# Local layers: feed forward's first matrix in two rounded parts and three fp32r products

## The chip, the cores and the metric

The kernel runs on one core of one Trainium2 chip. The metric is the device time of one execution in microseconds, the median of several runs. The engines are TensorE (PE, with its weight loads as PEld), VectorE (DVE), ScalarE (ACT), GpSimd (POOL) and SyncE (SP). Each works through its own queue in order, and they wait for each other by semaphores. All order in this kernel is written out by hand.

## What is computed

A stack of four blocks on x of 16 sequences of 256 tokens with 128 channels, each block followed by a residual and a layer norm. The second block, the local layers, is the one that matters here: six layers of windowed attention and a gated feed forward.

```python
for i in range(6):                                   # layers
    x = attn_layer(shift_tokens(x), Wqkv[i], qs[i], ks[i], Wo[i]) + x
    x = ffn_layer(shift_tokens(x), g[i], bln[i], W1[i], b1[i], W2[i], b2[i]) + x

def ffn_layer(x, g, bln, W1, b1, W2, b2):
    mu = x.mean(-1, keepdims=True)
    var = ((x - mu) ** 2).mean(-1, keepdims=True)
    xn = (x - mu) / jnp.sqrt(var + 1e-05) * g + bln
    hg = xn @ W1 + b1                                # W1: 128 x 682
    a, gate = jnp.split(hg, 2, -1)
    return a * jax.nn.gelu(gate, approximate=False) @ W2 + b2
```

`attn_layer` projects to 16 heads of 64 (Wqkv, 128 x 3072), normalises queries and keys per head, rotates them, attends within windows of 32 tokens and the window before, and projects back with Wo.

## The kernel before

The program has four stages: relative attention (the first 950 us or so), the local layers, a causal attention and a mixture of experts. The local layers work on one sequence of 256 tokens per pass, so that there are 6 x 16 = 96 passes, written as loops with the passes at a change of layer unrolled.

A pass of sequence n has four slots, j = 0 to 3; a slot is one tile of 128 tokens with half of the heads. The work is software-pipelined: in slot j TensorE projects the queries and keys that are four slots ahead (`project_qk`, `project_v`), turns the normalised and rotated ones two slots ahead (`turn_qk`, waiting for `qk_done`), turns the outputs of the current slot and the probabilities of the next one (`turn_outputs` L1579, `turn_probs` L1593), makes scores (`scores`, L1612), multiplies by Wo (`through_wo`, L1631) and by the values (`outputs`, L1641). The feed forward of the sequence before, f = n - 1, is spread over these slots: `turn_xn` (L1652) at the end of slot 1, `first_gates` in slot 2 behind the projections, `last_gate_and_value` in slot 2 behind the scores, `first_values` in slot 3 behind the projections, and `ffn_output` (L1681) in slot 0 of the next pass. Each of the first three is one call of `through_w1` (L1658), which multiplies a pair of the six chunks of W1 (128, 128 and 85 columns, twice) by the turned, normalised x (`xnT`, 128 x 256) into one bank of PSUM. An fp32 matmul stands in the trace as two passes, an fp32r one as one.

From the projection on the path is: ScalarE squares (L1798), VectorE multiplies by cosines and sines (L1943 to L1945) and sums the squares, and GpSimd adds the rotated terms (L1416), takes the reciprocal root by a power (L1420) and multiplies (L1427). These three are `normalise_rows`, once a slot. GpSimd also makes the layer norm's deviations in slot 0 (`deviations`, L1433 to L1438), splits the next x into a rounded part and the rest in slot 1 (`split_x`, L1444 and L1447), and at a change of layer makes the low parts of the new Wqkv (`low_part`, L1410):

```python
for s in range(SEQ):
    if front:
        normalise_rows(n + 1, s, n - 1 if ffn and s == 0 else None)
    if last_front and s == 0:
        layer_gains(l + 1)
    if x_follows and s == 1:
        split_x(n + 2)
```

ScalarE scales x by the deviations (`scale_x`, L1832, slot 1), copies the turned result with gain and bias to `xnT` (`turned_xn`, L1837, slot 1, ahead of the exponentials of slot 2), and applies the gelu to the gates (`gated`, L1843, slot 2, behind the values). The semaphore `xnT_done` tells TensorE that `xnT` is there; `w1_ld` that W1 has landed; `w_low` counts the low parts, six a layer, for TensorE and for ScalarE's load of the next Wqkv. SyncE issues the loads of W1 in the second pass of a layer, and the shifted copies of x and of the values in every pass.

Of the kernel before, what the change touches and what calls it, by code (L numbers as in the profile page):

```python
# [131 lines left out]
def build_program(nc, T, out):  # L132
    ctx = ExitStack()
    with ctx:
# [106 lines left out]
        with ExitStack() as st:  # L241
# [42 lines left out]
            ev_wr, tabs = sem("a_ev_wr"), sem("a_tabs")  # L284
# [6 lines left out]
            ROW, EXT, PRODUCT, PP, CHAIN = 2, 3, 4, 5, 6  # L291
            E_HIGH, E_LOW, EK_MASKED, EK_HIGH, EK_LOW = 6, 7, 8, 9, 11

            x_copied, queries_ok = sem("a_x_copied"), sem("a_queries_ok")
            far = sem("a_far")
# [6 lines left out]
            with nc.Block() as block:  # L302
                @block.sync
                def _(sp):
# [6 lines left out]
                    for name, t in (("L0_attn_Ek", 1), ("L0_attn_Eq", 2)):  # L311
# [12 lines left out]
                    sp.dma_start(tab_ext.rearrange("t d r -> d t r"), ext[:, 0:2, :]).then_inc(tabs, 16)  # L324
                    sp.wait_ge(tabs, 16)
                    sp.dma_start(ek_row, bass.AP(tab_ext, HD * NREX + KREV,
                                                 [[0, P // HD], [NREX, HD], [1, KJ]])).then_inc(tabs, 16)
                    sp.dma_start(eq_tab[:, :], bass.AP(tab_ext, 0, [[1, LB], [NREX, HD], [1, TABW]])).then_inc(tabs, 16)
                    sp.wait_ge(tabs, 16 * 3)
# [3 lines left out]
                def _(act):  # L333
# [6 lines left out]
                    for t in range(LT):  # L340
                        act.dma_start(e_col[:, t:t + 1], bass.AP(T["L0_attn_Eq"].tensor, t * (NREL - 1) * HD,
                                                                 [[0, P // HD], [1, HD], [1, 1]]),
                                      allow_slow_non_contiguous=True).then_inc(far, 16)
                        row = (1 - t) * (NREL - 1)
                        act.dma_start(ev_far[:, t, :], T["L0_attn_Ev"][row:row + 1, :].broadcast_to((P, HD))
                                      ).then_inc(far, 16)
# [8 lines left out]
                def _(pool):  # L355
# [11 lines left out]
                    pool.wait_ge(far, 16 * 2 * LT)  # L367
# [7 lines left out]
                    pool.wait_ge(ld_w, 48)  # L375
# [7 lines left out]
                    pool.wait_ge(tabs, 16 * 3)  # L383
# [773 lines left out]
        with ExitStack() as st:  # L1157
# [9 lines left out]
            w1 = sb(st, "b_w1", [P, 2 * FF])  # L1167
            w2 = sb(st, "b_w2", [P, 3, D])
# [55 lines left out]
            masked = sem("b_masked")  # L1224

            N_WA, N_LN, N_W1, N_W2 = 3, 2, 5, 3
            SEQ = 4
# [29 lines left out]
            with nc.Block() as block:  # L1257
# [148 lines left out]
                def _(pool):  # L1406
# [32 lines left out]

                    def split_x(n):  # L1440
# [19 lines left out]
                    def one_pass(l, b, front=True, ffn=True, last_front=False, new_front=False, x_follows=True,  # L1460
                                 last_norm=False):
# [24 lines left out]
                    nc.gpsimd.memset(zero[:, :], 0.0)  # L1486
                    nc.gpsimd.memset(ss_floor[:, :, :, 1], 1e-24).then_inc(filled, 1)
# [11 lines left out]
                    one_pass(0, 1, last_norm=True)  # L1499
                    for l in range(DEPTH - 1):  # L1500
# [5 lines left out]
                        one_pass(l + 1, 1)  # L1506
# [4 lines left out]
                    deviations(DEPTH * B - 1)  # L1511

                @block.tensor
                def _(pe):
# [24 lines left out]
                    def by_high(r, s, i, new_layer):  # L1539
                        hg, ts = s % SEQ // 2, slice(s % 2 * P, s % 2 * P + P)  # L1540
                        if new_layer is not None and s % 2 == 0:

                            pe.wait_ge(w_low, new_layer * 6 + (3 * hg + i + 1))
# [216 lines left out]
                def _(act):  # L1760
                    def load_projections(l):

                        act.wait_ge(w_low, l * 6)
# [1094 lines left out]
```

## Time and profile before

| | |
|---|---|
| median of 3 runs | 5020.37 us (5007.28 to 5029.31) |
| profiled execution | 5004.04 us, span 5002.2 us |
| mean granted TensorE clock | 0.972 of full speed |
| PE busy | 4560.0 us |
| DVE busy | 3696.6 us |
| ACT busy | 3399.6 us |
| POOL busy | 3558.5 us |

The span is the time from the first to the last instruction of the profiled execution. Busy time is the sum over instructions, matmuls are pipelined and their ends are modelled, and so two matmuls that overlap show by their starts how fast they follow each other. L with a number is a line of the kernel before. An idle time in brackets is followed by the instruction that ended it.

### The profile page before, as it was taken

To read this page: it belongs to the slowest core of one execution; us is meant where nothing else is said; L and a number is where in the kernel's file an instruction comes from. 1 tells how busy PE (TensorE), PEld (TensorE's weight loads), DVE (VectorE), ACT (ScalarE), POOL (GpSimd) and SP (SyncE) were. 2 spreads that over 40 slices of the span, in tenths; PEclk is the share of its full clock that TensorE was granted. 3 is DMA by queue.
4 is the path that set the end of the run, shared out by engine and by line. 5 is a ranking of instruction groups with operands and counts; after the bars stand their busy time and mean duration, and the time that the engine had idled before them with its cause. 6 is when DMAs were issued, how large, how long until landed. Compare 5 with 4: busy or idle time off the path is not lost. (4 is left out here: it accounts for less than half of the span.)

```text
span 5002.2 us, 202509 instructions
## 1 busy us (share of the span) xinstructions
PE 4560.0 (91%) x82160; PEld 3754.4 (75%) x82160; DVE 3696.6 (74%) x7406; ACT 3399.6 (68%) x6468; POOL 3558.5 (71%) x2507
## 2 busy tenths in 40 slices
PE   6888888799999999999999999999999997888879
PEld 4777777678887888788877887888877885555557
DVE  4877777788887888778877888788877884555544
ACT  3565565577777777777777777777777774666664
POOL 3334334499999999989999999999999995222212
PEclk8999999999999999999999999999999998999889
DMA  4333333332223222332223222322232221000000
GB/s 119 98 101 112 98 104 105 93 84 69 68 69 88 70 68 69 73 83 69 69 72 85 70 69 70 87 69 70 68 74 70 69 68 40 1 0 0 0 1 18
DMA packets 500471, 338.98 MB, mean 68 GB/s; under 512 B 222559, under 2 KB 489084, under 8 KB 499213
## 3 DMA queue, kind: packets, MB, share of 16 engines
q1 hardware_dynamic: 493566, 320.55, 25.3%
q10 hardware_dynamic: 6544, 13.18, 0.9%
q8 instruction: 280, 4.59, 0.4%
q14 instruction: 81, 0.66, 0.0%
HBM read 60.06 MB, written 54.58 MB: 23 GB/s over the span
## 5 line engine op out<-in xcount | busy, mean ns | idle before, releaser
L1420 POOL TENSOR_TENSOR b_rnorm<-b_ss,neghalf 128x16 f32<-128x16 f32 x384 | 1118.2, 2912 | 25.1 <-DVE b_ss L1956 21.5
L1416 POOL TENSOR_TENSOR b_rot<-b_t 128x1024 f32<-128x1024 f32 x384 | 909.5, 2369 | 75.3 <-DVE b_t L1945 74.6
L1943 DVE TENSOR_TENSOR b_t<-psum,b_cosg 128x1024 f32<-128x1024 f32 x384 | 469.6, 1223 | 426.3 <-ACT b_sq L1798 420.3
L1427 POOL TENSOR_TENSOR b_qk<-b_rot,b_rnorm 128x1024 f32<-128x1024 f32 x384 | 731.0, 1904 | 42.8 <-POOL b_rnorm L1420 2.7
L1544 PE MATMUL psum<-b_w_hi,b_xT_parts 128*128 128x512 f32 x1152 | 528.0, 458 | 28.6 <-issue 19.3
L1798 ACT ACTIVATE b_sq<-psum 128x1024 f32<-128x1024 f32 x384 | 392.1, 1021 | 221.9 <-PE psum L1549 221.5
L1950 DVE TENSOR_REDUCE b_ss_floor<-b_sq 128x16 f32<-128x1024 f32 x384 | 464.3, 1209 | 0.0
L1549 PE MATMUL psum<-b_w_hi,b_xT_parts 128*128 128x512 f32 x1152 | 459.9, 399 | 0.0
L1545 PE MATMUL psum<-b_w_lo,b_xT_parts 128*128 128x512 f32 x1152 | 457.3, 397 | 0.0
L1631 PE MATMUL psum<-shared,b_oT 128*128 128x128 f32 x3072 | 425.2, 281 | 0.8 <-ACT b_oT L1816 0.8
L1533 PE MATMUL psum<-ident,b_qk 128*128 128x128 f32 x3072 | 405.9, 275 | 21.3 <-DVE b_o L1982 15.3
L1533 PEld LDWEIGHTS psum<-ident,b_qk 128*128 128x128 f32 x3072 | 360.0, 142 | 84.9 <-DVE b_o L1982 25.7
L1631 PEld LDWEIGHTS psum<-shared,b_oT 128*128 128x128 f32 x3072 | 380.0, 191 | 27.2 <-issue 1.5
L1821 ACT ACTIVATE b_pr<-b_pr 128x512 f32<-128x512 f32 x384 | 241.6, 629 | 217.0 <-DVE b_pr L1966 197.2
L1982 DVE TENSOR_TENSOR b_o<-psum,b_rs 128x256 f32<-128x256 f32 x768 | 326.2, 425 | 26.5
L1641 PE MATMUL psum<-b_v_win,b_prT 64*32 64x65 f32 x24576 | 336.4, 225 | 3.9 <-issue 3.8
L1612 PE MATMUL psum<-b_kT,b_qTs 64*32 64x64 f32 x24576 | 333.3, 224 | 0.4 <-issue 0.4
L1658 PE MATMUL psum<-b_xnT,b_w 128*128 128x256 f32 (+1 forms) x1152 | 306.2, 388 | 16.8 <-DVE b_hid L2006 2.9
L1612 PEld LDWEIGHTS psum<-b_kT,b_qTs 64*32 64x32 f32 x24576 | 270.6, 105 | 61.5 <-issue 49.4
L1641 PEld LDWEIGHTS psum<-b_v_win,b_prT 64*32 64x32 f32 x24576 | 272.1, 105 | 51.5 <-issue 5.0
L1816 ACT COPY b_oT<-psum 128x512 f32<-128x512 f32 x384 | 232.5, 605 | 112.6 <-PE psum L1579 112.5
L2357 ACT ACTIVATE c_probs<-psum,c_nmax 128x256 f32<-128x256 f32 x512 | 200.9, 482 | 117.5 <-DVE c_nmax L2424 117.2
(271 smaller groups left out, 11545.8 us busy)
## 6 DMA issues: line engine op xcount, KB each, us to landing
b_v_win<-b_v SPq DMA_DIRECT2D x2304, 65.0 KB
keyed<-shared SPq DMA_DIRECT2D x64, 768.0 KB, 4.7
b_v_win<-b_v SPq DMA_DIRECT2D x1152, 32.5 KB
a_logits<-keyed SPq DMA_DIRECT2D x128, 160.0 KB, 3.1
oa<-XR SPq DMA_DIRECT2D x1024, 2.0 KB
xcur<-X SPq DMA_DIRECT2D x111, 128.0 KB, 4.3
shared<-in_L_ffn_Wqkv_dram ACTq DMA_DIRECT2D x6, 1536.0 KB
a_logits<-keyed SPq DMA_DIRECT2D x64, 128.0 KB, 3.0
```

Source lines behind the costliest of these rows:

```text
L1416: nc.gpsimd.tensor_tensor(rot[:, i, :, :], t1[:, i, :, :], t2[:, i, :, :], ALU.add).then_inc(rot_done, 1)
L1420: nc.gpsimd.tensor_tensor(rnorm[:, i, :], ss[:, i, :], neghalf[:, :], ALU.pow).then_inc(rn_done, 1)
L1427: nc.gpsimd.tensor_tensor(qk[:, i, :, :], rot[:, i, :, :], rnorm[:, i, :, None].broadcast_to((P, 16, BD)), ALU.mult).then_inc(qk_done, 1)
L1533: last = nc.tensor.transpose(r[:, p * P:(p + 1) * P], qk[:, s % 2, a * 8 + 2 * p:a * 8 + 2 * p + 2, :].rearrange("p h d -> p (h d)"), iden ...
L1544: nc.tensor.matmul(r, xT_hi[:, ts], w_hi[:, piece(hg, i)], start=True, stop=False)
L1545: nc.tensor.matmul(r, xT_hi[:, ts], w_lo[:, piece(hg, i)], start=False, stop=False)
L1549: return nc.tensor.matmul(r, xT_lo[:, ts], w_hi[:, piece(hg, i)], start=False, stop=True)
L1612: last = nc.tensor.matmul(bank[3 + j][qs, p * 2 * WIN:(p + 1) * 2 * WIN], qTs[at, p, qs], kT[at, p, keys], start=False, stop=(p == 3), ski ...
L1631: last = nc.tensor.matmul(bank_c[:, 0:D], oT[:, p, :], wo[:, 4 * (s % SEQ // 2) + p, :], start=(p == 0), stop=(p == 3))
L1641: last = nc.tensor.matmul(r[qs, p * (BD + 1):(p + 1) * (BD + 1)], prT[at, p, qs], v_win[at, s % NV, c, p, :], start=(p == 0), stop=(p == 3 ...
L1943: nc.vector.tensor_tensor(t14, x4, tab(cosg, slice(0, BD), BD), ALU.mult)
L1950: nc.vector.tensor_reduce(ss_floor[:, t, :, 0], sq[:, :].rearrange("p (h d) -> p h d", d=BD), AX.X, ALU.add).then_inc(ss_done, 1)
```

## The change

W1 and its input are split in two rounded fp32r parts each, a high one and the rest. The product becomes high x high + low x high + high x low, three fp32r products accumulated in PSUM in the place of one fp32 product. W1's parts are made by GpSimd once a layer (`split_w1`, slot 1 of the second pass, behind `split_x`); the high part of x comes from a second ScalarE activation, the low one from a GpSimd subtraction (`split_xn`, ahead of slot 2's `normalise_rows`). TensorE's `first_gates` waits for `xn_split` in the place of `xnT_done`, and at a new layer for `w_low` in the place of `w1_ld`. Two columns of zeros are appended to W1's parts, since chunks of 85 columns become 86. Counters of `w_low` go from six to eight a layer. In the first stage two semaphores are merged into others, so that GpSimd waits for all of one group of loads where it waited for four of them first.

```diff
+            w1_hi, w1_lo = sb(st, "b_w1_hi", [P, 2 * FF + 2], F32R), sb(st, "b_w1_lo", [P, 2 * FF + 2], F32R)
+            xn_parts = sb(st, "b_xn_parts", [P, 2, S], F32R)
...
+                    def split_xn(f):
+                        pool.wait_ge(xnT_done, 2 * f + 2)
+                        nc.gpsimd.tensor_tensor(xn_parts[:, 1, :], xnT[:, :], xn_parts[:, 0, :].bitcast(F32),
+                                                ALU.subtract).then_inc(xn_split, 1)
+
+                    def split_w1(l):
+
+                        both = slice(0, 2 * FF)
+                        pool.wait_ge(w1_ld, (l + 1) * (16 * N_W1))
+                        nc.gpsimd.tensor_tensor(w1_hi[:, both], w1[:, :], ones[:, 0:1].broadcast_to((P, 2 * FF)),
+                                                ALU.mult).then_inc(w_low, 1)
+                        pool.wait_ge(w_low, l * N_LOW + 7)
+                        nc.gpsimd.tensor_tensor(w1_lo[:, both], w1[:, :], w1_hi[:, both].bitcast(F32),
+                                                ALU.subtract).then_inc(w_low, 1)
...
                         for s in range(SEQ):
+                            if ffn and s == 2:
+                                split_xn(n - 1)
                             if front:
                                 normalise_rows(n + 1, s, n - 1 if ffn and s == 0 else None)
...
+                            if new_ffn and s == 1:
+                                split_w1(l)
...
+                    for parts in (w1_hi, w1_lo):
+                        nc.gpsimd.tensor_tensor(parts[:, 2 * FF:], ones[:, 0:2], ones[:, 0:2], ALU.subtract)
...
-                            last = nc.tensor.matmul(ffn_bank[0:w, j * S:(j + 1) * S], w1[:, k:k + w], xnT[:, :],
-                                                    start=(j == 0), stop=(j == 1), skip_group_check=True)
+                            w += w % 2
+                            for i, (weight, part) in enumerate(((w1_hi, 0), (w1_lo, 0), (w1_hi, 1))):
+                                last = nc.tensor.matmul(ffn_bank[0:w, j * S:(j + 1) * S], weight[:, k:k + w],
+                                                        xn_parts[:, part, :], start=(j == 0 and i == 0),
+                                                        stop=(j == 1 and i == 2), skip_group_check=True)
                         last.then_inc(h_full, 1)
 
                     def first_gates(f, new_ffn):
                         if new_ffn is not None:
-                            pe.wait_ge(w1_ld, (new_ffn + 1) * (16 * N_W1))
-                        pe.wait_ge(xnT_done, f + 1)
+                            pe.wait_ge(w_low, (new_ffn + 1) * N_LOW)
+                        pe.wait_ge(xn_split, f + 1)
                         through_w1(3, 4)
...
                         nc.scalar.activation(xnT[:, :], ffn_bank[:, 0:S], ACT.Identity, bias=lnb[:, 0:1],
+                                             scale=lng[:, 0:1]).then_inc(xnT_done, 1)
+                        nc.scalar.activation(xn_parts[:, 0, :], ffn_bank[:, 0:S], ACT.Identity, bias=lnb[:, 0:1],
                                              scale=lng[:, 0:1]).then_inc(xnT_done, 1)
...
-            ev_wr, tabs = sem("a_ev_wr"), sem("a_tabs")
+            ev_wr = sem("a_ev_wr")
...
-                    pool.wait_ge(far, 16 * 2 * LT)
+                    pool.wait_ge(ld_w, 16 * (3 + 2 * LT))
```

## Rows read from the trace of the kernel before

**Rows 1.** The page's busy line: time, share of the span, instructions.
```profile
PE 4560.0 (91%) x82160; PEld 3754.4 (75%) x82160; DVE 3696.6 (74%) x7406; ACT 3399.6 (68%) x6468; POOL 3558.5 (71%) x2507
```

**Rows 2.** L1433 on GpSimd: count, duration in ns, first and last start.
```profile
L1433 POOL TENSOR_TENSOR b_fvar<-b_mv,b_eps x96: 186/195/212, 1045.7 to 4213.3; 128x2 f32<-128x2 f32 x96
```

**Rows 3.** Waits from 1000 to 4200 us: total, times, longest.
```profile
POOL b_rot L1416 <- DVE b_t L1945: 73.4, 88, 1.8
```

**Rows 4.** Timeline of TensorE, one pass: start, duration, engine, line, count [idle before].
```profile
2510.58 0.50 PE L1544 MATMUL psum<-b_w_hi,b_xT_parts 128*128 128x512 f32 x1
...
2517.72 0.44 PE L1652 MATMUL psum<-ident,b_xn 128*128 128x128 f32 x2
...
2520.96 1.02 PE L1658 MATMUL psum<-b_xnT,b_w 128*128 128x256 f32 x4
2522.23 0.66 PE L1579 MATMUL psum<-ident,b_o 128*128 128x128 f32 x4 [0.25 <-ACT b_qTs L1785]
...
2524.47 1.09 PE L1658 MATMUL psum<-b_xnT,b_w 128*85 128x256 f32 x4
2525.40 1.05 PE L1631 MATMUL psum<-shared,b_oT 128*128 128x128 f32 x8
...
2527.17 0.50 PE L1544 MATMUL psum<-b_w_hi,b_xT_parts 128*128 128x512 f32 x1
...
2530.24 1.03 PE L1658 MATMUL psum<-b_xnT,b_w 128*128 128x256 f32 x4
2531.10 0.60 PE L1579 MATMUL psum<-ident,b_o 128*128 128x128 f32 x4
...
2532.86 0.66 PE L1519 MATMUL psum<-ident,b_x_parts 128*128 128x128 f32 x4
...
2535.24 0.47 PE L1544 MATMUL psum<-b_w_hi,b_xT_parts 128*128 128x512 f32 x1
```

**Rows 5.** Timeline of GpSimd, the same pass.
```profile
2507.90 2.36 POOL L1416 TENSOR_TENSOR b_rot<-b_t 128x1024 f32<-128x1024 f32 x1 [1.00 <-DVE b_t L1945]
...
2516.40 2.38 POOL L1416 TENSOR_TENSOR b_rot<-b_t 128x1024 f32<-128x1024 f32 x1
...
2524.34 0.73 POOL L1447 TENSOR_TENSOR b_x_parts<-xcur,b_x_parts 128x256 fp32r<-128x256 f32 x1
2525.03 2.35 POOL L1416 TENSOR_TENSOR b_rot<-b_t 128x1024 f32<-128x1024 f32 x1
...
2532.43 2.37 POOL L1416 TENSOR_TENSOR b_rot<-b_t 128x1024 f32<-128x1024 f32 x1
...
2540.46 2.36 POOL L1416 TENSOR_TENSOR b_rot<-b_t 128x1024 f32<-128x1024 f32 x1 [0.54 <-DVE b_t L1945]
```

**Rows 6.** Timeline of all engines, the same pass, three instructions of ScalarE and VectorE.
```profile
2518.19 0.56 ACT L1837 ACTIVATE b_xnT<-psum,b_lnb,b_lng 128x256 f32<-128x256 f32 x1 [1.70 <-PE psum L1652]
...
2523.54 0.87 ACT L1843 ACTIVATE b_gel<-psum,b_b 128x256 f32<-128x256 f32 x2
...
2531.67 0.68 DVE L1945 TENSOR_TENSOR b_t<-psum,b_sing 128x512 f32<-128x512 f32 x1
```

**Rows 7.** Timeline of TensorE in the first stage, fp32r products of 256 columns.
```profile
319.42 0.27 PE L654 MATMUL psum<-a_k_diag,a_e_parts 128*128 128x256 f32 x1
...
319.77 0.40 PE L650 MATMUL psum<-a_k_diag,a_q_parts 128*128 128x256 f32 x2
```

**Rows 8.** Timeline of TensorE at two changes of layer.
```profile
2048.93 0.66 PE L1652 MATMUL psum<-ident,b_xn 128*128 128x128 f32 x2 [3.57 <-ACT b_xn L1832]
...
2054.69 1.02 PE L1658 MATMUL psum<-b_xnT,b_w 128*128 128x256 f32 x4
...
2587.45 0.66 PE L1652 MATMUL psum<-ident,b_xn 128*128 128x128 f32 x2 [3.84 <-ACT b_xn L1832]
...
2591.95 1.03 PE L1658 MATMUL psum<-b_xnT,b_w 128*128 128x256 f32 x4
```

**Rows 9.** Windows: length, busy PE, PEld, DVE, ACT, POOL, clock, DMA share, GB/s.
```profile
2049.00:2054.00 5.00, 5.00 (x17) 4.30 (x18) 0.75 (x1) 4.13 (x7) 5.00 (x4) 0.50 0.37 91
```

More of the change, by code:

```diff
@@ L291, in build_program @@
             ROW, EXT, PRODUCT, PP, CHAIN = 2, 3, 4, 5, 6
+            TURNED, TABLES = 4, 6
             E_HIGH, E_LOW, EK_MASKED, EK_HIGH, EK_LOW = 6, 7, 8, 9, 11
             x_copied, queries_ok = sem("a_x_copied"), sem("a_queries_ok")
-            far = sem("a_far")
             def window_blocks(mt, hh):
@@ L323, in _ @@
                     sp.wait_ge(made, EXT)
-                    sp.dma_start(tab_ext.rearrange("t d r -> d t r"), ext[:, 0:2, :]).then_inc(tabs, 16)
-                    sp.wait_ge(tabs, 16)
+                    sp.dma_start(tab_ext.rearrange("t d r -> d t r"), ext[:, 0:2, :]).then_inc(ld_e, 16)
+                    sp.wait_ge(ld_e, 16 * TURNED)
                     sp.dma_start(ek_row, bass.AP(tab_ext, HD * NREX + KREV,
-                                                 [[0, P // HD], [NREX, HD], [1, KJ]])).then_inc(tabs, 16)
-                    sp.dma_start(eq_tab[:, :], bass.AP(tab_ext, 0, [[1, LB], [NREX, HD], [1, TABW]])).then_inc(tabs, 16)
-                    sp.wait_ge(tabs, 16 * 3)
+                                                 [[0, P // HD], [NREX, HD], [1, KJ]])).then_inc(ld_e, 16)
+                    sp.dma_start(eq_tab[:, :], bass.AP(tab_ext, 0, [[1, LB], [NREX, HD], [1, TABW]])).then_inc(ld_e, 16)
+                    sp.wait_ge(ld_e, 16 * TABLES)
                     sp.wait_ge(ld_x, 16)
@@ L342, in _ @@
                                                                  [[0, P // HD], [1, HD], [1, 1]]),
-                                      allow_slow_non_contiguous=True).then_inc(far, 16)
+                                      allow_slow_non_contiguous=True).then_inc(ld_w, 16)
                         row = (1 - t) * (NREL - 1)
                         act.dma_start(ev_far[:, t, :], T["L0_attn_Ev"][row:row + 1, :].broadcast_to((P, HD))
-                                      ).then_inc(far, 16)
+                                      ).then_inc(ld_w, 16)
                     act.dma_start(X[:, :, :], x_in).then_inc(ld_x, 16)
@@ L374, in _ @@
                     pool.wait_ge(set_ok, E_LOW)
-                    pool.wait_ge(ld_w, 48)
                     for w, rep in ((wq, wq_rep), (wk, wk_rep)):
@@ L382, in _ @@
                     pool.wait_ge(ld_c, 16 * 6)
-                    pool.wait_ge(tabs, 16 * 3)
+                    pool.wait_ge(ld_e, 16 * TABLES)
                     nc.gpsimd.tensor_tensor(ek_masked, ek_row[:, None, :].broadcast_to((P, 4, KJ)),
@@ L1223, in build_program @@
             gel_done, hid_done = sem("b_gel_done"), sem("b_hid_done")
-            masked = sem("b_masked")
+            masked, xn_split = sem("b_masked"), sem("b_xn_split")
             N_WA, N_LN, N_W1, N_W2 = 3, 2, 5, 3
+            N_LOW = 6 + 2
             SEQ = 4
@@ L1498, in _ @@
                     one_pass(0, 0, ffn=False)
-                    one_pass(0, 1, last_norm=True)
+                    one_pass(0, 1, last_norm=True, new_ffn=True)
                     for l in range(DEPTH - 1):
@@ L1505, in _ @@
                         one_pass(l + 1, 0)
-                        one_pass(l + 1, 1)
+                        one_pass(l + 1, 1, new_ffn=True)
                     with pool.Fori(2, B - 2) as b:
@@ L1511, in _ @@
                     deviations(DEPTH * B - 1)
+                    split_xn(DEPTH * B - 1)
                 @block.tensor
@@ L1541, in by_high @@
                         if new_layer is not None and s % 2 == 0:
-                            pe.wait_ge(w_low, new_layer * 6 + (3 * hg + i + 1))
+                            pe.wait_ge(w_low, new_layer * N_LOW + (3 * hg + i + 1))
                         nc.tensor.matmul(r, xT_hi[:, ts], w_hi[:, piece(hg, i)], start=True, stop=False)
@@ L1761, in load_projections @@
                     def load_projections(l):
-                        act.wait_ge(w_low, l * 6)
+                        act.wait_ge(w_low, l * N_LOW)
                         act.wait_ge(gains, l * 6)
```

2 lines of the change are left out of this document (1 added, 1 removed).

## The prediction

> **What bounds the kernel now.** I read the page's busy line first [rows 1]: TensorE is busy 91% of the span and GpSimd 71%, but these are averages over three stages. The change touches only the middle one, the local layers, where 96 sequences (6 layers of 16) pass through the same loop. The first instruction of GpSimd's deviations marks each pass [rows 2]: 96 of them between 1045.7 and 4213.3 us, so (4213.3 - 1045.7) / 95 = 33.3 us a pass, and that is 3.2 ms of the 5.0. Next I took one ordinary pass from the timelines of TensorE and of GpSimd [rows 4, 5]. Slot 0 of GpSimd's pass begins at 2507.90 and again at 2540.46: a pitch of 32.56 us.
>
> Both engines are nearly full in it. TensorE runs from group to group and waits once, 0.25 us at L1579. GpSimd runs its four slots end to end; only slot 0's rotation waits for VectorE's rotated terms, 1.00 us in one pass and 0.54 in the next (in all, 73.4 us over 88 times [rows 3]). So there are two coupled queues. TensorE's projection of slot j feeds ScalarE's squares, VectorE's terms and then GpSimd's slot j: 2527.17 to 2532.43, 5.26 us for slot 3, and 2535.24 to 2540.46, 5.22 us for slot 0 [rows 4, 5]. GpSimd's result is read by TensorE two slots later. This second half of the loop has several us of slack: slot 1's products are finished before the split of x that ends at 2524.34 + 0.73 = 2525.07, and TensorE reads them only behind the projection of 2527.17. The slack is what keeps TensorE the bound. What I have to find out is whether the change uses it up.
>
> **The products alone.** Before, one pair of chunks is four fp32 passes, 2530.24 to 2531.10, 0.86 us [rows 4]. After, it is six fp32r products of 256 columns. This form is in the trace, in the first stage: four of them in a row, each with its own weights, start between 319.42 and 319.77, three steps in 0.35, so 0.117 us each [rows 7]. Six are 0.70 us, 0.16 less than now. Three pairs a pass give 0.48 us, over 96 passes 46 us, if nothing else moved. (A chunk of 86 columns instead of 85 is taken at nothing: the step is set by the 256 columns and the load together.)
>
> Here a rule of the Trainium skill speaks against the change: "TensorE: Matmul & The Clock Gate", Part 3, "What overlaps and what doesn't", says that a weight load overlaps a running matmul only where the two use different row groups. By it the six loads, all of full height, would stand between the products. The row decides against it: with loads of that height, the step is 0.117 us.
>
> **The new wait, which is the main term.** The first gates no longer wait for xnT but for xn_split, which GpSimd raises in `split_xn`. Its place is ahead of slot 2, that is behind everything in slot 1, the split of the next x included. In this pass that is 2525.03 [rows 5]. TensorE is at the first gates at 2520.96 [rows 4]. The operand itself was ready at 2518.19 + 0.56 = 2518.75 [rows 6], so it waited for nothing there until now. The subtraction is 128x256 with fp32r out, the shape of L1447: 0.73 us [rows 5]. TensorE therefore stops for about 2525.03 + 0.73 - 2520.96 = 4.8 us, and behind it in its queue stand the turned outputs and probabilities, the scores, the last gate, Wo, and then slot 3's projection, on which GpSimd's slot 3 depends. So the wait closes a loop over both engines, and the pass can be no shorter than this loop. Let T be the start of the first gates.
>
> TensorE up to slot 3's projection: first gates 0.70; L1579, L1593 and L1612 together 2531.10 to 2532.86, 1.76; last gate 0.77 (now 2524.47 to 2525.40, 0.93, less 0.16); L1631 and L1641 1.77 (2525.40 to 2527.17) [rows 4]. Sum 5.00. Today it takes 6.21, because ScalarE comes late to the gates (its gelu starts at 2523.54 [rows 6], 1.7 us behind 2520.96 + 0.86). During the stall ScalarE empties its queue, so I take this delay as gone. If it stays, the sum is 1.2 larger.
>
> Slot 3 on GpSimd could start at T + 5.00 + 5.26 = T + 10.3. Slot 0's projection follows at 5.00 + 8.07 (2527.17 to 2535.24) - 0.16 = T + 12.9, and its rotation 5.22 later, at T + 18.1. GpSimd is through slot 3 shortly before (10.3 + 7.5, a slot that waits for its terms: 8.5 less the 1.0 of deviations in slot 0), so T + 18.1 holds. Then come slot 0, 8.50 (2507.90 to 2516.40), slot 1 with the split of x, 8.63 (to 2525.03), the subtraction, 0.73, and a handoff of 0.08, as between VectorE's last term (2531.67 + 0.68 [rows 6]) and 2532.43. Next T: 18.13 + 8.50 + 8.63 + 0.73 + 0.08 = T + 36.07. Against 32.56 this is 3.5 us more a pass. TensorE comes back to the first gates at T + 12.9 + 7.9 + 10.4 = T + 31.2 (slot 0 to slot 1: 2510.58 + 32.56 - 2535.24 = 7.9; slot 1 to the gates: 2520.96 - 2510.58 = 10.4), so it idles 4.9 us in every pass.
>
> **The clock.** The trace has gaps of nearly this length. At layer changes, where the program puts low parts of Wqkv into GpSimd's queue ahead of the deviations, TensorE waits 3.57 and 3.84 us for ScalarE's normalised rows [rows 8]. Just afterwards the granted clock is 0.50, which is 1.2 instead of 2.4 GHz [rows 9]. From L1652 to the first gates takes 2517.72 to 2520.96, 3.24 us, in the ordinary pass [rows 4], and 5.76 and 4.50 us behind those gaps [rows 8]: 2.5 and 1.3 us lost. The same page of the Trainium skill, Part 1, says that the slow clock is the default and that activity lifts it; the trace agrees. Behind a 4.9 us gap in every pass I expect the same, and the work slowed (gates, turns, scores, last gate) is exactly the 5.00 of the loop. I take 1.8 a pass, a bit under the mean of 1.9, because the many small score products may not be bound by the clock. The ends are 1.3 and 2.5.
>
> **Rest.** ScalarE's second activation, 0.56 us [rows 6], stands ahead of slot 2's squares, so slot 2's terms come 0.6 later. TensorE idles there in the new order, so this costs nothing. With the stall gone it would fall on GpSimd's slot 2. The split of W1 is two GpSimd instructions of 682 columns a layer, at L1447's rate 682 / 256 x 0.73 = 1.9 us each, 23 us over six layers, in slot 1 and so in the loop. Against it, some of the low parts at layer changes fall into GpSimd's new wait ahead of slot 3 (2.9 us). I take +10, with ends 0 and 25. The semaphores merged in the first stage and the zeroed pad columns are one-time: nothing, at most 2 us. The last sequence adds the subtraction and the second activation once, 1 to 2 us.
>
> **Sum.** 94 passes have the full wait (the first has no earlier one, the last has an idle GpSimd): 94 x 3.5 = 329, clock 94 x 1.8 = 169, rest 12. The profiled execution took 5004.0 us (5002.2 in the span): 5004 + 510 = 5514. The median of the runs, 5020, lies 0.3% above it, inside the 0.5% that a measurement of this kernel can tell from no change. I say 5515.
>
> **Rivals.**
> The clock stays up: the gaps are no hindrance, or TensorE recovers at once. Then 5004 + 329 + 12 = 5345. For it: ordinary passes show full clock throughout. Against: both rows behind gaps shorter than this one. Chance 0.08.
> Loads don't overlap (the skill's rule above): a product then takes a load, which by the same rows is not longer than a step, plus a step, 0.23 us, and the pair 1.4 instead of 0.70. Two pairs lie in the loop: 94 x 1.4 = 130 more, 5645. Against: rows 7. Chance 0.02.
> GpSimd is the bound, and the split only adds to its queue: 0.73 a pass against 0.54 of idle time, 0.2 x 94 = 18 us, 5022: no change. It asks that the first gates wait little. Chance 0.03.
> Other side, the split is ready in time: TensorE keeps all of the 0.48 x 96 = 46 us, 4960 to 4975, faster. It decides this if GpSimd can finish slot 1 by 2520.96 - 0.73, that is 4.8 us earlier than now. For it: GpSimd's products lie several us ahead of their readers. Against: slot 1's rotation cannot start before slot 1's projection plus 5.2 (2510.58 + 5.2), and 8.6 + 0.7 more puts the split at 2525.1 even on an otherwise idle GpSimd. Chance 0.03.
> The forecast holds the remaining 0.84.
>
> **How the numbers follow.** The forecast's own ends: clock 1.3 with the loop 0.3 shorter gives 94 x 4.5 + 12 = 435, 5440; clock 2.5 and some of ScalarE's delay kept (0.3) gives 94 x 6.3 + 25 = 617, 5620. The low end goes down towards the first rival, 5400, to leave out no more than 2 in 10. Faster 0.03, same 0.03, slower 0.94.
>
> **What would show it.** TensorE idle 4 to 6 us ahead of the first gates' products, released by GpSimd's subtraction, 90 times and more. A pitch of GpSimd's deviations near 38 us. GpSimd waiting 3 to 5 us for VectorE's terms ahead of slot 3. Granted clock 0.5 for some us behind each gap, so a mean clock clearly under 0.97. A pair of gates in 0.70 us at full clock. I am wrong if the first gates don't wait, if the wait is hidden by GpSimd running in another order, or if the gap leaves the clock alone.

## The result and the profile after

The changed kernel takes 5604.9 us (median of 4 runs, 5601.8 to 5608.4) against 5019.0 for the kernel before in the same runs: 1.117 times as long, 95% interval 1.114 to 1.119. The profiled execution has a span of 5604.1 us.

The page's busy line and its line of granted clock in 40 slices, to be held against [rows 1]:

```profile
PE 4695.0 (84%) x82736; PEld 3935.6 (70%) x82736; DVE 3705.7 (66%) x7406; ACT 3472.6 (62%) x6564; POOL 3654.2 (65%) x2617
...
PEclk8999999899998999899999999999999999889888
```

GpSimd has only 96 us more work and TensorE 135 us more busy time; the span is 602 us longer. (The 135 us come with the stall and the slow clock, not with the products: the first experiment below has the same matmuls without the stall, and its TensorE is busy for 4542.1 us.) So the time is in waits. The first instruction of the deviations, now L1438, against [rows 2]:

```profile
L1438 POOL TENSOR_TENSOR b_fvar<-b_mv,b_eps x96: 185/197/204, 1047.8 to 4797.4; 128x2 f32<-128x2 f32 x96
```

(4797.4 - 1047.8) / 95 = 39.47 us a pass, against 33.34: 6.13 us more, 582 us over 95 passes. Of the other 20 us, 2 lie ahead of the first pass and 18 behind the last one, nearly all in the causal attention and the mixture of experts, which the change does not touch. This tail takes between 788 and 812 us in the kernels of this document, at mean granted clocks there from 0.88 down to 0.85; the kernel before has 789 us at 0.88, the changed one 807 at 0.86. These 18 us do not go with the new wait: the longest tail, 812 us, is that of a kernel below in which the split is early and the stall is gone. Why the clock there differs was not examined.

The waits of all engines from 1000 to 4750 us (total, times, longest), against [rows 3]:

```profile
PE psum L1688 <- POOL b_xn_parts L1447: 521.0, 94, 9.8
...
POOL b_rnorm L1425 <- DVE b_ss L1989: 385.3, 273, 3.9
...
POOL b_rot L1421 <- DVE b_t L1978: 191.6, 179, 2.0
...
PEld psum L1688 <- POOL b_w_lo L1457: 53.3, 6, 10.2
```

TensorE waits 521 us, 94 times, for GpSimd's subtraction (L1447), 5.5 us each: some 5.0 in an ordinary pass and up to 9.8 around the changes of layer. Before, the first gates waited for nothing worth a line. GpSimd waits 192 us for VectorE's terms where it waited 73, and 385 us at its power (L1425), a wait that I had not written down.

One ordinary pass on TensorE, from its first gates (L1688), against [rows 4]; brackets are the idle time before:

```profile
2610.99 0.58 PE L1688 MATMUL psum<-b_xn_parts,b_w_hi 128*128 128x256 f32 x1 [4.99 <-POOL b_xn_parts L1447]
...
2612.01 0.41 PE L1688 MATMUL psum<-b_xn_parts,b_w_lo 128*128 128x256 f32 x1
2612.22 0.41 PE L1688 MATMUL psum<-b_xn_parts,b_w_hi 128*128 128x256 f32 x1
2612.44 1.05 PE L1607 MATMUL psum<-ident,b_o 128*128 128x128 f32 x4
...
2614.26 0.86 PE L1640 MATMUL psum<-b_kT,b_qTs 64*32 64x64 f32 x64
2615.04 0.35 PE L1688 MATMUL psum<-b_xn_parts,b_w_hi 128*86 128x256 f32 x1
...
2615.83 1.05 PE L1659 MATMUL psum<-shared,b_oT 128*128 128x128 f32 x8
2616.81 0.86 PE L1669 MATMUL psum<-b_v_win,b_prT 64*32 64x65 f32 x64
2617.60 0.50 PE L1572 MATMUL psum<-b_w_hi,b_xT_parts 128*128 128x512 f32 x1
```

The first gates end 4.99 us of waiting. They and the turns (L1607, L1621) run slowly; from the scores at 2614.26 on the pace is the old one (0.78 us from them to the last gate, 0.79 in the run with the gap filled). The same pass on GpSimd, against [rows 5]:

```profile
2610.22 0.72 POOL L1447 TENSOR_TENSOR b_xn_parts<-b_xnT,b_xn_parts 128x256 fp32r<-128x256 f32 x1
...
2616.74 2.91 POOL L1425 TENSOR_TENSOR b_rnorm<-b_ss,neghalf 128x16 f32<-128x16 f32 x1 [3.48 <-DVE b_ss L1989]
...
2622.86 2.37 POOL L1421 TENSOR_TENSOR b_rot<-b_t 128x1024 f32<-128x1024 f32 x1 [1.16 <-DVE b_t L1978]
...
2631.28 2.36 POOL L1421 TENSOR_TENSOR b_rot<-b_t 128x1024 f32<-128x1024 f32 x1 [0.92 <-DVE b_t L1978]
...
2639.87 2.37 POOL L1421 TENSOR_TENSOR b_rot<-b_t 128x1024 f32<-128x1024 f32 x1
...
2648.49 0.72 POOL L1447 TENSOR_TENSOR b_xn_parts<-b_xnT,b_xn_parts 128x256 fp32r<-128x256 f32 x1
```

With T = 2610.99: slot 2's power waits 3.48 us, slot 3's rotation starts at T + 11.9, slot 0's at T + 20.3, slot 1's at T + 28.9, the next subtraction at T + 37.5, and the pass is 38.3 us long. The windows ahead of the gap, behind it and a little later (columns as in [rows 9]):

```profile
2600.00:2605.00 5.00, 5.00 (x152) 4.39 (x152) 4.61 (x11) 3.43 (x8) 5.00 (x3) 1.00 0.35 90
2611.00:2614.00 3.00, 3.00 (x14) 2.94 (x14) 0.00 (x0) 1.31 (x3) 2.25 (x1) 0.50 0.38 92
2616.00:2621.00 5.00, 5.00 (x92) 4.34 (x92) 3.00 (x9) 4.57 (x7) 4.12 (x2) 1.00 0.00 0
```

The granted clock is 1.00, then 0.50 (1.2 GHz) behind the gap, then 1.00. The mean clock of the span fell from 0.972 to 0.919.

### The profile page after: what moved, and what is told of

Read it like the earlier page. It is cut to its first block and busy times, and to the rows that moved or that the text cites. A ratio compares the mean times of both kernels' runs of the same rounds, so it can differ in the third digit from the quotient of the medians.

```text
span 5604.1 us, 203938 instructions
## 1 busy us (share of the span) xinstructions
PE 4695.0 (84%) x82736; PEld 3935.6 (70%) x82736; DVE 3705.7 (66%) x7406; ACT 3472.6 (62%) x6564; POOL 3654.2 (65%) x2617
## 5 line engine op out<-in xcount | busy, mean ns | idle before, releaser
L1425 POOL TENSOR_TENSOR b_rnorm<-b_ss,neghalf 128x16 f32<-128x16 f32 x384 | 1118.6, 2913 | 385.8 <-DVE b_ss L1989 385.5
L1688 PE MATMUL psum<-b_xn_parts,b_w_hi 128*128 128x256 f32 (+1 forms) x1152 | 352.3, 363 | 528.7 <-POOL b_xn_parts L1447 524.8
L1688 PEld LDWEIGHTS psum<-b_xn_parts,b_w_hi 128*128 128x128 f32 (+1 forms) x1152 | 246.7, 233 | 587.0 <-POOL b_xn_parts L1447 513.0
L1995 DVE TENSOR_REDUCE b_m_own<-psum 128x8 f32<-128x512 f32 x384 | 262.3, 683 | 518.0 <-PE psum L1640 517.5
L1876 ACT ACTIVATE b_gel<-psum,b_b 128x256 f32<-128x256 f32 (+1 forms) x288 | 125.8, 471 | 556.8 <-PE psum L1688 556.8
L1640 PE MATMUL psum<-b_kT,b_qTs 64*32 64x64 f32 x24576 | 351.2, 238 | 1.2 <-issue 1.2
L1640 PEld LDWEIGHTS psum<-b_kT,b_qTs 64*32 64x32 f32 x24576 | 285.2, 113 | 81.2 <-issue 81.0
```

The lines of the kernel that those rows point to most:

```text
L1425: nc.gpsimd.tensor_tensor(rnorm[:, i, :], ss[:, i, :], neghalf[:, :], ALU.pow).then_inc(rn_done, 1)
L1640: last = nc.tensor.matmul(bank[3 + j][qs, p * 2 * WIN:(p + 1) * 2 * WIN], qTs[at, p, qs], kT[at, p, keys], start=False, stop=(p == 3), ski ...
L1688: last = nc.tensor.matmul(ffn_bank[0:w, j * S:(j + 1) * S], weight[:, k:k + w], xn_parts[:, part, :], start=(j == 0 and i == 0), stop=(j = ...
```

## Experiments

All but one start from the changed kernel. Ratios are to the kernel before in the same batch, with 95% intervals; the changed kernel itself has 1.117. Passes are measured between the deviations; "ordinary" passes are those in the loop, away from a change of layer: 32.8 us before, 38.3, 38.5 and 39.2 in turn after, 38.7 on average.

**No split of xn on GpSimd.** The kernel leaves out the low part of x; its third product takes the high part once more, so that the number of products stays.

```diff
-                            if ffn and s == 2:
-                                split_xn(n - 1)
...
-                        pe.wait_ge(xn_split, f + 1)
+                        pe.wait_ge(xnT_done, 2 * f + 2)
...
-                            for i, (weight, part) in enumerate(((w1_hi, 0), (w1_lo, 0), (w1_hi, 1))):
+                            for i, (weight, part) in enumerate(((w1_hi, 0), (w1_lo, 0), (w1_hi, 0))):
```

> The changed kernel without GpSimd's split of xn: TensorE waits for ScalarE's second activation alone, and the third product takes the high part of x again (the low part of x is left out, all else stays, the three fp32r products and ScalarE's second activation included). Theory (the place of the split in GpSimd's queue costs everything): the three pairs save 0.48 us a pass against the kernel before and nothing waits, 4970 to 4990 us, mean clock back at 0.97. Rival (products, their weight loads or ScalarE's second activation carry a part of the loss): above 5100 us.

Measured: 5076.7 us, 1.0136 (1.0119 to 1.0153), mean clock 0.965. Nearly nine tenths of the loss go with this one wait and the slow clock behind it, so the theory's main part holds; but 4970 to 4990 was missed by 90 us, and the kernel is slower than the one before, not faster. Its passes:

```profile
L1438 POOL TENSOR_TENSOR b_fvar<-b_mv,b_eps x96: 192/197/213, 1046.1 to 4273.9; 128x2 f32<-128x2 f32 x96
```

(4273.9 - 1046.1) / 95 = 33.98 us. Ordinary passes take 33.05, not 32.3. TensorE's waits in it (L1604 is the turn of the outputs, L1685 the product with W1):

```profile
PE psum L1604 <- ACT b_qTs L1813: 63.8, 83, 0.9
PE psum L1685 <- POOL b_w_lo L1457: 46.6, 6, 9.1
```

and the first of the two in the kernel before, which has no counterpart to the second:

```profile
PE psum L1579 <- ACT b_qTs L1785: 20.1, 86, 0.3
```

So two further waits stood behind the stall: TensorE waits 64 us in place of 20 for ScalarE's copies in slot 2, and 47 us in six waits for W1's low part. That they are costs is tested below. One of these, at a change of layer:

```profile
2150.77 0.58 PE L1685 MATMUL psum<-b_xn_parts,b_w_hi 128*128 128x256 f32 x1 [7.51 <-POOL b_w_lo L1457]
```

**fp32 products, wait kept.**

```diff
-                            w += w % 2
-                            for i, (weight, part) in enumerate(((w1_hi, 0), (w1_lo, 0), (w1_hi, 1))):
-                                last = nc.tensor.matmul(ffn_bank[0:w, j * S:(j + 1) * S], weight[:, k:k + w],
-                                                        xn_parts[:, part, :], start=(j == 0 and i == 0),
-                                                        stop=(j == 1 and i == 2), skip_group_check=True)
+                            last = nc.tensor.matmul(ffn_bank[0:w, j * S:(j + 1) * S], w1[:, k:k + w], xnT[:, :],
+                                                    start=(j == 0), stop=(j == 1), skip_group_check=True)
```

> The changed kernel with W1's products in fp32 again, two passes a chunk as before; the splits, the second activation and the wait for the split of xn stay. Theory: the loss is all there, and the loop is longer by the two pairs that lie in it, 2 x 0.16 us x 94 = 30 us: 5625 to 5650 us. Rival (the products carry it): 5020 to 5100 us.

Measured: 5634.5 us, 1.1244 (1.1225 to 1.1262): 0.0076 or 38 us above the changed kernel, with an interval of some 15 us either way. The loss is all there without any of the new products, and what they are worth agrees with what was taken for the two pairs in the loop (30 us).

**The gap filled.** TensorE makes idle products while it waits.

```diff
+                        pe.wait_ge(xnT_done, 2 * f + 2)
+                        for _ in range(40):
+                            nc.tensor.matmul(ffn_bank[:, S:2 * S].rearrange("p (a c) -> p a c", a=2), ident_bf[:, :],
+                                             ident_bf[:, None, :].broadcast_to((P, 2, P)), start=True, stop=True,
+                                             skip_group_check=True)
                         pe.wait_ge(xn_split, f + 1)
```

> The changed kernel with 40 idle bf16 products of 256 columns (about 0.11 us each, 4.4 us) into the unused half of bank 7, between ScalarE's result and TensorE's wait for the split. The wait stays, TensorE is busy during most of it. Theory of the clock: no fall of the granted clock in the passes, mean clock 0.97 or more, each pass shorter by 1.8 us, 94 x 1.8 = 169: 5425 to 5450 us. Rival (the clock has no part, the wait alone is the loss): within 10 us of 5605.

Measured: 5469.7 us, 1.0914 (1.0895 to 1.0933), mean clock 0.964 (0.97 was expected): 0.0254 or 127 us less than the changed kernel, by adding work. The clock has a part, and the rival is out; the time lies 20 us above the range given. Timeline of TensorE, and of GpSimd, in one pass:

```profile
2585.43 4.54 PE L1698 MATMUL psum<-ident_bf 128*128 128x256 bf16 x40
2590.56 0.39 PE L1688 MATMUL psum<-b_xn_parts,b_w_hi 128*128 128x256 f32 x1 [0.59 <-POOL b_xn_parts L1447]
...
2595.69 0.50 PE L1572 MATMUL psum<-b_w_hi,b_xT_parts 128*128 128x512 f32 x1
...
2598.76 0.28 PE L1688 MATMUL psum<-b_xn_parts,b_w_hi 128*128 128x256 f32 x1
2598.88 0.28 PE L1688 MATMUL psum<-b_xn_parts,b_w_lo 128*128 128x256 f32 x1
...
2603.97 0.49 PE L1572 MATMUL psum<-b_w_hi,b_xT_parts 128*128 128x512 f32 x1 [0.26 <-issue]
```

```profile
2589.77 0.74 POOL L1447 TENSOR_TENSOR b_xn_parts<-b_xnT,b_xn_parts 128x256 fp32r<-128x256 f32 x1
...
2594.83 2.91 POOL L1425 TENSOR_TENSOR b_rnorm<-b_ss,neghalf 128x16 f32<-128x16 f32 x1 [2.00 <-DVE b_ss L1994]
...
2600.95 2.37 POOL L1421 TENSOR_TENSOR b_rot<-b_t 128x1024 f32<-128x1024 f32 x1 [1.16 <-DVE b_t L1983]
...
2609.38 2.37 POOL L1421 TENSOR_TENSOR b_rot<-b_t 128x1024 f32<-128x1024 f32 x1 [0.93 <-DVE b_t L1983]
```

The 40 products take 4.5 us, 0.59 us of idling remain, and slot 3's projection comes 5.13 us behind the first gates (2590.56 to 2595.69) against 6.61 in the changed kernel (2610.99 to 2617.60): 1.5 us of this stretch were the clock. The passes:

```profile
L1438 POOL TENSOR_TENSOR b_fvar<-b_mv,b_eps x96: 186/195/217, 1045.6 to 4668.5; 128x2 f32<-128x2 f32 x96
```

(4668.5 - 1045.6) / 95 = 38.14 us; ordinary ones are all 36.8. So of the 5.9 us by which an ordinary pass grew, 4.0 are the wait and 1.9 the clock (1.5 in the pass of 38.3 us shown, more in those of 38.5 and 39.2). In ordinary passes the granted clock now stays up (columns as in [rows 9]):

```profile
1150.00:1540.00 390.00, 381.21 (x7703) 327.95 (x7701) 291.07 (x621) 269.16 (x469) 336.84 (x204) 1.00 0.24 61
```

The 1.9 us hold for ordinary passes alone; 94 x 1.9 would be 179 us, and 127 were gained. A part of the difference is the experiment's own. In the second pass of a layer the idle products stand behind the wait for W1's parts, where they fill no gap but follow one:

```profile
1060.42 7.34 PE L1698 MATMUL psum<-ident_bf 128*128 128x256 bf16 x40 [9.05 <-POOL b_w_lo L1457]
```

These six passes take 46.3 to 48.3 us against 42.6 to 43.8 in the changed kernel, 26 us together, which is as much as the 20 us that the range was missed by.

**One more subtraction ahead of the split, and one ahead of slot 3.** The same instruction at two places of GpSimd's queue.

```diff
                             if ffn and s == 2:
+                                nc.gpsimd.tensor_tensor(spare[:, :].rearrange("p (t c) -> p t c", t=LT),
+                                                        ident[:, None, :].broadcast_to((P, LT, P)),
+                                                        ident[:, None, :].broadcast_to((P, LT, P)), ALU.subtract)
                                 split_xn(n - 1)
```

> The changed kernel with one more GpSimd subtraction of 128x256 (0.73 us, its result unused) right ahead of the split of xn. Theory of the loop over both engines: it lies in the loop, 94 x 0.73 = 69 us more than the changed kernel, 5665 to 5685 us. Rival (TensorE's wait is set by something else than GpSimd's queue): 5600 to 5610 us.

In the second, the same lines stand under `if ffn and s == 3:`, without the split.

> The changed kernel with one more GpSimd subtraction of 128x256 (0.73 us, its result unused) ahead of slot 3's rotation, where GpSimd waits 1.1 us for VectorE's terms. Theory of the loop: hidden in that wait, 5595 to 5615 us. Rival (GpSimd's total work sets the time): 94 x 0.73 = 69 us more, 5665 to 5685 us, as with the same instruction ahead of the split.

Measured: ahead of the split 5652.3 us, 1.1280 (1.1261 to 1.1299), 0.0112 or 56 us above the changed kernel, less than the 69 expected; its passes alternate between 38.9 and 39.6 us. The instruction put in, with broadcast operands, takes 0.62 us and not 0.73:

```profile
2589.80 0.62 POOL L1486 TENSOR_TENSOR b_spare<-ident 128x256 fp32r<-128x256 f32 x1
2590.37 0.73 POOL L1448 TENSOR_TENSOR b_xn_parts<-b_xnT,b_xn_parts 128x256 fp32r<-128x256 f32 x1
```

It holds the split up by 0.57 us, and 94 x 0.57 = 54 us is what the loop asks for. Ahead of slot 3 the result is 5595.9 us, 1.1173 (1.1152 to 1.1194), no difference. GpSimd's amount of work is not the bound; what lies between two of its subtractions is.

**The split at other places of slot 1.** Between rotation and power, and behind the power:

```diff
                         nc.gpsimd.tensor_tensor(rot[:, i, :, :], t1[:, i, :, :], t2[:, i, :, :],
                                                 ALU.add).then_inc(rot_done, 1)
+                        if split_of is not None:
+                            split_xn(split_of)
```

```diff
                         if deviations_of is not None:
                             deviations(deviations_of)
+                        if split_of is not None:
+                            split_xn(split_of)
```

> The changed kernel with the split of xn between the rotation and the power of GpSimd's slot 1 instead of ahead of slot 2. ScalarE's second activation ends about 0.6 us after slot 1's rotation, so GpSimd waits that long, and the low part is there before TensorE comes. Theory (place): no stall of TensorE, GpSimd then has 32.9 us of work and waits a pass and becomes the bound: 32.9 to 33.1 against 32.6 to 32.8 us, 5010 to 5050 us. Rival (any work added to GpSimd costs as much as it did): over 5300 us.

> The changed kernel with the split of xn behind the power of GpSimd's slot 1. TensorE then waits about 1.4 to 1.7 us at the first gates; the loop is 18.1 - 1.2 (ScalarE's delay at the gates stays in part) + 8.5 + 2.4 + 2.9 + 0.7 + 0.1, 32 to 33 us, a gap too short to lower the clock by the cases so far (the shortest that did was 2.5 us). Theory: 5000 to 5060 us, clock 0.97. If the gap does lower the clock: 5120 to 5250 us and a mean clock of 0.95 or less.

Measured: behind the rotation 5086.1 us, 1.0149 (1.0131 to 1.0168), ordinary passes 33.05 as without any split; it missed its range by 36 us, and its trace has the two waits found above, 63 and 51 us. Behind the power 5152.4 us, 1.0284 (1.0267 to 1.0301), 92 us above the theory's range. The time lies in the range that was given for a fall of the clock (5120 to 5250), but the mean clock is 0.959 and not 0.95 or less: neither case holds as it was written. TensorE's waits there:

```profile
PE psum L1691 <- POOL b_xn_parts L1449: 163.5, 90, 4.6
PE psum L1691 <- POOL b_w_lo L1459: 49.7, 6, 9.5
```

In ordinary passes the wait for the subtraction is 1.5 to 1.6 us, as expected (the mean of 1.8 comes from up to 4.6 us around the changes of layer), and there the clock stays up, as expected too (columns as in [rows 9]):

```profile
1110.00:1280.00 170.00, 160.14 (x3474) 137.20 (x3475) 137.32 (x293) 127.53 (x223) 159.80 (x96) 1.00 0.27 67
```

These passes are 33.45 us long. The rest of its excess lies around the changes of layer: passes of 34.0 to 43.5 us there, with the six waits for W1 and falls of the clock in some of them, once behind a wait of 1.82 us (at 1098.67). The expectation has 2.5 us as the shortest gap behind which the clock had fallen. That is right for the local layers of the kernel before, but not for its causal attention (a line of TensorE's timeline, and the window behind it with columns as in [rows 9]):

```profile
4357.83 0.33 PE L2279 MATMUL psum<-ident,c_o 128*128 128x128 f32 x1 [1.86 <-DVE c_q_parts L2437]
```

```profile
4358.00:4364.00 6.00, 6.00 (x35) 4.07 (x34) 3.09 (x12) 2.64 (x6) 0.89 (x2) 0.53 0.00 0
```

So the length of the one gap does not tell by itself whether the clock falls.

**The subtraction on VectorE.**

```diff
-                        nc.gpsimd.tensor_tensor(xn_parts[:, 1, :], xnT[:, :], xn_parts[:, 0, :].bitcast(F32),
+                        nc.vector.tensor_tensor(xn_parts[:, 1, :], xnT[:, :], xn_parts[:, 0, :].bitcast(F32),
                                                 ALU.subtract).then_inc(xn_split, 1)
...
+                            if j == 2 and ffn:
+                                split_xn(f)
                             if ok(j + 4):
                                 rotate(part, j + 4, m + 4, front)
```

> The changed kernel with the subtraction of xn on VectorE, ahead of slot 2's rotation, where VectorE waits 2 us for ScalarE's squares. Theory: neither TensorE nor GpSimd waits for it, and the products' gain remains, 94 x 0.48 = 45 us: 4965 to 4990 us. Rival (the second activation on ScalarE delays slot 2's squares by 0.56 us and this now reaches GpSimd, which is nearly full): 5010 to 5040 us.

Measured: 5072.2 us, 1.0138 (1.0113 to 1.0164), the same as with no split at all. VectorE has room for it; the result is above both ranges (by 32 us above the rival's). Four more kernels price the two costs found.

**High part on VectorE too, without ScalarE's second activation.**

```diff
-                        nc.scalar.activation(xn_parts[:, 0, :], ffn_bank[:, 0:S], ACT.Identity, bias=lnb[:, 0:1],
-                                             scale=lng[:, 0:1]).then_inc(xnT_done, 1)
...
-                        dve.wait_ge(xnT_done, 2 * f + 2)
+                        dve.wait_ge(xnT_done, f + 1)
+                        nc.vector.tensor_copy(xn_parts[:, 0, :], xnT[:, :]).then_inc(xn_high, 1)
+                        dve.wait_ge(xn_high, f + 1)
```

> As the run with the subtraction on VectorE, but the high part of xn is now a VectorE copy of ScalarE's result, and ScalarE's second activation is gone. Theory (what was left of the loss is two terms: 0.5 us a pass from the second activation, since ScalarE's queue in slot 2 is as full as TensorE's, and 47 us of waits for W1's parts): 90 x 0.5 = 45 us less than with the activation, 5020 to 5035 us, TensorE's waits for the turned queries back at 20 us from 64. Rival (the 33.05 us pass comes from the products or from VectorE): 5065 to 5080.

Measured: 5042.7 us, 1.0063 (1.0048 to 1.0078), ordinary passes 32.6. TensorE's waits:

```profile
PE psum L1680 <- POOL b_w_lo L1452: 46.7, 6, 9.1
...
PE psum L1599 <- ACT b_qTs L1808: 31.3, 81, 0.4
```

This is 0.0075 or 38 us less than with the second activation, give or take 15 (45 expected), and 8 us above the range; the wait for ScalarE is at 31 us, not quite the 20 of before. The wait for W1 is as it was.

**W1 split one slot earlier.**

```diff
-                            if new_ffn and s == 1:
+                            if new_ffn and s == 0:
                                 split_w1(l)
```

> As the run with the subtraction on VectorE (ScalarE's second activation stays), but GpSimd splits W1 behind slot 0 of the second pass of a layer and not behind slot 1. Theory: W1 has landed by then, TensorE's six waits of about 7.8 us go, less a delay of 3.4 us of GpSimd's slot 1 that partly shows: 25 to 45 us less than 5072, 5027 to 5047 us. Rival (the delay of slot 1 is as dear): no change.

Measured: 5032.3 us, 1.0044 (1.0031 to 1.0058), inside its range, and 0.0094 or 47 us less than with the split of W1 behind slot 1, give or take 15. The passes that took 41 to 43 us take 36 to 37, which is 36 us for the six.

**Both.**

> Both of these: high and low part of xn on VectorE, and W1 split behind slot 0. Theory: all three costs are gone and 0.3 to 0.48 us a pass of the products' gain remain, 4970 to 4990 us, faster than the kernel before (about 5011). Rival (the products gain nothing, because ScalarE or GpSimd hold the pass at 32.8 us): 5005 to 5020.

Measured: 5000.2 us (12 runs) against 5007.8 (21 runs), 0.9984 (0.9973 to 0.9995). It is the fastest of the kernels, 8 us or 0.16% below the one before. The interval leaves out 1, but this is within the 0.5% that I called no change. The time falls between the theory's range (4970 to 4990) and the rival's (5005 to 5020), and neither holds as written. The wait for ScalarE's copies, and the passes:

```profile
PE psum L1599 <- ACT b_qTs L1808: 33.3, 80, 2.1
```

```profile
L1438 POOL TENSOR_TENSOR b_fvar<-b_mv,b_eps x96: 190/195/212, 1044.4 to 4203.3; 128x2 f32<-128x2 f32 x96
```

(4203.3 - 1044.4) / 95 = 33.25 us, 0.09 less than before; ordinary passes 32.6, 0.2 less.

**The kernel before with ScalarE's activation twice.** The only one that starts from the kernel before.

```diff
                         nc.scalar.activation(xnT[:, :], ffn_bank[:, 0:S], ACT.Identity, bias=lnb[:, 0:1],
+                                             scale=lng[:, 0:1])
+                        nc.scalar.activation(xnT_again[:, :], ffn_bank[:, 0:S], ACT.Identity, bias=lnb[:, 0:1],
                                              scale=lng[:, 0:1]).then_inc(xnT_done, 1)
```

> The kernel before, with a second ScalarE activation of the turned x into a tile that nobody reads, and nothing else: the disputed cost by itself. Theory (ScalarE's queue in slot 2 sets the pass together with TensorE): 0.5 us on 90 passes, 5050 to 5060 us. Rival (ScalarE has room, being busy 68% of the span): within 10 us of the kernel before.

Measured: 5040.7 us, 1.0066 (1.0049 to 1.0084): 33 us for a 0.56 us instruction on an engine that is busy 68% of the span, 9 us below the theory's range. The direction is the theory's, and the rival is out. TensorE's wait for ScalarE in slot 2:

```profile
PE psum L1580 <- ACT b_qTs L1786: 52.8, 86, 0.7
```

## Why the prediction was right

The chain of causes came out as forecast: the subtraction's place, TensorE's stall, the loop over both engines, the slow clock behind the stall. The size is 90 us short (5515 against 5605), and the measured time lies only 15 us inside the upper end of the range. By the profiled executions 510 us were forecast and 602 measured: the forecast is short by some 47 us in the loop, by 9 in the clock and by 15 in the rest of the local layers, and 20 lie outside them, where nothing was forecast.

**The new wait.** Right in its place, its cause and nearly its length: TensorE idle 4.9 us in each pass was forecast; 5.0 was measured in ordinary passes and 5.5 on average, 94 times, released by GpSimd's subtraction. Without the split the loss is 0.014 in place of 0.117, and with it and the old products it is 0.124.

**The loop.** Forecast 3.5 us a pass, measured 4.0 with the gap filled (36.8 against 32.8). In that kernel, T = 2590.56, slot 3's rotation is at T + 10.4 where 10.3 was said, and slot 0's at T + 18.8 where 18.1 was said. The term that was too small is the step from slot 3's projection to slot 0's: 8.28 us (2595.69 to 2603.97), taken at 7.9, and from there to the rotation 5.41, taken at 5.22. Over 94 passes this term is some 50 us. The first of these steps was read from a pass that is not quite an ordinary one. In [rows 4] TensorE needs 2.38 us from turning the next x (L1519, 2532.86) to slot 0's projection (2535.24). In the pass ahead of it the projection has idle time in front:

```profile
2502.48 0.49 PE L1544 MATMUL psum<-b_w_hi,b_xT_parts 128*128 128x512 f32 x1 [0.31 <-issue]
```

The median of this step over all passes is 2.60 us in the kernel before and 2.73 with the gap filled, with some 0.26 of idle time. The pitch of 32.56 us is of the same pass and is short by as much against the ordinary 32.8, so that in absolute terms the loop is longer than forecast by 0.7 us (36.8 against 36.07) and in growth by 0.5. That the short step and the short pitch cancel in part is luck.

**The clock.** Forecast 1.8 us a pass with ends 1.3 and 2.5, measured 1.9 in ordinary passes, by filling the gap. What it costs around the changes of layer was not measured by itself.

**GpSimd's power in slot 2.** Left out of the working: the sum of squares that it reads stands behind the maxima of the scores in VectorE's queue, and the scores behind the first gates in TensorE's. Of the wait of 3 to 5 us that was forecast ahead of slot 3's rotation, 1.16 us are there, and 3.48 stand at this power of slot 2 instead. The power's waits come to 385 us, but slot 2 still ends (2616.74 + 2.91 + 0.14 + 1.91 = 2621.70) before slot 3's terms are there (2622.86), so it cost nothing. The idle instruction of 0.61 us ahead of slot 3 cost nothing either.

**W1's split.** The two instructions take 1.32 and 1.62 us, not 1.9 each, and hold the subtraction up by 2.98 (it starts at 1697.42):

```profile
1694.44 1.32 POOL L1454 TENSOR_TENSOR b_w_hi<-b_w,ones 128x682 fp32r<-128x682 f32 x1
1695.84 1.62 POOL L1457 TENSOR_TENSOR b_w_lo<-b_w,b_w_hi 128x682 fp32r<-128x682 f32 x1
```

The first gates of that pass wait 7.90 us in place of 5.0. Over six layers this is 18 us in the changed kernel, where I took 10 after a credit for the low parts of Wqkv. I did not follow who waits once the stall is gone: TensorE then comes to the first gates some 7.5 us before W1's parts are done (9 in the first layer), 47 us in all. What the local layers lost beyond the common wait and clock is 582 - 94 x 5.9 = 27 us; what makes up the other 9 was not examined.

**ScalarE's second activation.** Right for this kernel, where TensorE idles anyway. The sentence on what happens once the stall is gone named GpSimd; the runs show TensorE waiting for ScalarE's copies as well, and the activation costs 33 us in the kernel before. Where the subtraction is on VectorE, 38 us go with it (there the high part becomes a VectorE copy).

**The products.** 46 us were forecast if nothing else moved. In the loop they are worth 38 us, give or take 15, where two pairs lie in it. In the last kernel with the products, where the split of xn and of W1 are out of TensorE's way, 8 us of the time and 0.2 us of 0.48 in an ordinary pass arrive; its TensorE still waits 33 us for ScalarE's copies where 20 was the wait before. That the first pair's gain is lost to ScalarE, which comes late to the gelu as it did before, is argued from the queue and not shown.

The growth of the profiled execution, divided by these terms: 94 x 4.0 + 94 x 1.9 + 27 + 20 outside the local layers = 602. This is no independent check, since 27 and 20 are what the others leave. The rivals: the clock does not stay up, loads do overlap, GpSimd's load is not the bound, and a split that is ready in time does not give a faster kernel by itself, so that the other side's 4960 to 4975 was wrong in size and in sign for this design (5072 to 5087 us with the split in time and all else as in the changed kernel). And the page's shares in [rows 1] are averages over four stages, not three.

## What to carry to other kernels

When a producer moves to another engine, find its position in that engine's queue and set it beside the moment at which the consumer asks. Here the operand was 0.73 us of work, and 6 us a pass of everybody's time, 4 for the wait and 2 for the clock, because it stood behind a slot. Follow the chain once around the loop over both engines: its length is the new pass. Work of which an engine has plenty of room on average (ScalarE at 68%, W1's split once a layer) must be placed against the one slot in which its reader waits. And the steps of a loop are better read from several passes: the one pass read here had a step 0.2 us shorter than most, and the sum counts it 94 times.

## What the runs showed of the hardware

Idle work can make a kernel faster: 40 bf16 products in front of a wait took 127 us off, by keeping the granted clock at 1.00 over a gap of 5 us. Gaps of 5 us in every pass halved it behind each of them; gaps of 1.5 to 1.6 us in ordinary passes left it at 1.00, but elsewhere it fell behind gaps of 1.82 and 1.86 us, so that the one gap's length does not decide it. The Trainium skill, "TensorE: Matmul & The Clock Gate", Part 1, has the slow clock as the idle state, which these runs bear out.

Where the clock falls in each pass, the pass lengths repeat in a pattern (38.3, 38.5, 39.2 in the changed kernel; 38.9, 39.6 with the extra subtraction), and where it does not, they are all alike (36.8 with the gap filled). The mean still follows the loop: an instruction that holds the split up by 0.57 us made the passes 0.59 us longer on average over all of them (40.06 against 39.47).

fp32r products of 256 columns, each with a load of its own, follow each other at 0.12 us (2598.76 and 2598.88 in the timeline of the filled gap), and at 0.21 under the halved clock (2612.01 and 2612.22 in that of the changed kernel).
